# Moving unit 0's content load ahead of other transfers, and the last content products into the first thirteen chunks of maxima

### What is the reference?

```python
kv_c = x @ W_kv                      # 32 latents, RMS-normed
kv_c = kv_c * rsqrt(mean(kv_c * kv_c) + EPS) * g_kv
q_c = x @ W_q                        # 64 latents
k_content, v = heads(kv_c @ W_kdec, 8), heads(kv_c @ W_vdec, 8)
q_content = heads(q_c @ W_qdec, 8)
k_rope, q_rope = rope(heads(x @ W_krope, 32)), rope(heads(q_c @ W_qrope, 32))
q, k = concat(q_content, q_rope), concat(k_content, k_rope)
attn = softmax(causal(q @ k.T / sqrt(40)))
x = x + (attn @ v) @ W_o
...
```

### What does the change do?

On SyncE, the load of unit 0's content rows now stands after the rotary query rows of heads 0 and 1 and ahead of those of heads 2 and 3; the loads of latents 2 and 3 and of the next rotary weights stand behind them. Of piece 3 (the last of batch 1), the key product on TensorE stands behind chunk 5 of the maxima and its turn, the query product behind chunk 8; the high parts on ScalarE stand between the first and the second row of maxima, the low parts on VectorE behind the reductions of chunks 7 and 9. `high_weights(1)` comes after both rows of maxima. Piece 2 keeps its place.

```diff
--- before.py
+++ after.py
@@ -485,13 +485,14 @@
             store_content(0)
             store_content(1)
             load_rotary(0, 0, 1)
+            load_rotary(0, 1, 1)
+            load_content(0)
+            for j in range(2, HG):
+                load_rotary(0, j, 1)
             load_latents(2)
             load_latents(3)
             sp.wait_ge(wk_full, 8)
             load_rot(1)
-            load_content(0)
-            for j in range(1, HG):
-                load_rotary(0, j, 1)
             for i in (2, 3):
                 store_content(i)
 
@@ -777,11 +778,11 @@
                         act.wait_ge(ld_stk[(v - 1) % 2][j], 96 * ((v + 1) // 2))
                 act.activation(rot[a][0][:, CH * c:CH * c + CH], t1[:, i % 3, :], ACT.Copy).then_inc(h_ready, 1)
 
-            def content_high(i):
-
-                for a in range(2):
+            def content_high(i, parts=(0, 1)):
+
+                for a in parts:
                     act.wait_ge(cond, 2 * i + a + 1)
-                    if i == 2:
+                    if i >= 2:
 
                         act.wait_ge(con_st[a], 64)
                     act.activation(con_h[a][i % 2].bitcast(F32R), con_bank[a][i][:, :], ACT.Copy).then_inc(conh, 1)
@@ -798,8 +799,6 @@
                                val_bank[i][:, :].rearrange("p (t h d) -> p t h d", t=KT, h=H),
                                ACT.Copy).then_inc(vsd, 4)
             content_high(2)
-            content_high(3)
-            high_weights(1)
 
             def max_copy(v, m):
 
@@ -874,6 +873,9 @@
             for m in range((LEAD - 2) // KT):
                 max_copy(0, m)
                 max_row(0, m)
+                if m == 0:
+                    content_high(3)
+            high_weights(1)
 
 
             for b in range(B):
@@ -1029,16 +1031,16 @@
                 dve.tensor_tensor(out=kvn[RQ:RQ + RKV, c], in0=bank[4 + i][RQ:RQ + RKV, :],
                                   in1=kvc[RQ:RQ + RKV, c], op=ALU.mult).then_inc(kvnd, 1)
 
-            def content_low(i):
-
-                for a in range(2):
+            def content_low(i, parts=(0, 1)):
+
+                for a in parts:
                     dve.wait_ge(conh, 2 * i + a + 1)
                     dve.tensor_tensor(out=con_l[a][i % 2].bitcast(F32R), in0=con_bank[a][i][:, :],
                                       in1=con_h[a][i % 2], op=ALU.subtract).then_inc(conl, 1)
 
             for q in range(4, 8):
                 rotate(0, q, bank[q % 4])
-            for i in range(4):
+            for i in range(3):
                 content_low(i)
 
             dve.wait_ge(vsd, NT)
@@ -1256,6 +1258,8 @@
             for n in range(LEAD):
                 m, k = chunk_of(n)
                 row_max(0, m, k)
+                if n in (7, 9):
+                    content_low(3, ((n - 7) // 2,))
 
             first = mix(0)
 
@@ -1415,16 +1419,21 @@
 
             pe.wait_ge(gscaled, 2)
 
-            def content(i):
+            def content_k(i):
 
                 c = slice(CH * i, CH * i + CH)
                 pe.wait_ge(kvnd, i + 1)
                 pe.matmul(con_bank[0][i][:, :], wkd[kv, :], kvn[kv, c], start=True, stop=True).then_inc(cond, 1)
+
+            def content_q(i):
+
+                c = slice(CH * i, CH * i + CH)
                 pe.wait_ge(wk_free, 5 + i)
                 pe.matmul(con_bank[1][i][:, :], wqd[:, :], qcf[:, c], start=True, stop=True).then_inc(cond, 1)
 
-            content(0)
-            content(1)
+            for i in range(2):
+                content_k(i)
+                content_q(i)
             for i in range(4):
 
                 pe.wait_ge(conl, 2 * i + 1 if i < 2 else 2 * (i - 2) + 2)
@@ -1432,8 +1441,8 @@
                     mm = pe.matmul(val_bank[i][:, P * t:P * t + P], kvn[kv, CH * i + P * t:CH * i + P * t + P],
                                    wvd[kv, :], start=True, stop=True)
                 mm.then_inc(vpd, 1)
-            content(2)
-            content(3)
+            content_k(2)
+            content_q(2)
 
             def max_chunk(u, m, k):
 
@@ -1553,6 +1562,10 @@
 
                         pe.wait_ge(conl, 5)
                     turn_max(0, n // KT - 1)
+                if n == 5:
+                    content_k(3)
+                if n == 8:
+                    content_q(3)
 
 
             pe.wait_ge(conl, 8)
```

### What did one profiled run look like?

How to read it: one execution, slowest core, us unless ns; L and a number is a source line. 1 busy time by engine, 2 the same in 40 slices (tenths; PEclk the granted TensorE clock), 3 DMA queues, 4 the chain that set the end, 5 groups by cost and what they waited for, 6 DMA issues and landing times.

```text
span 563.6 us, 10165 instructions
## 1 busy us (share of the span) xinstructions
PE 506.1 (90%) x2770; PEld 309.8 (55%) x2770; DVE 378.8 (67%) x1083; ACT 306.4 (54%) x755; POOL 252.6 (45%) x428
## 2 busy tenths in 40 slices
PE   1999789999999999999889889998889789999990
PEld 1546245544545544645534444553343678999990
DVE  7351577778878878778758767887771566555652
ACT  2723143755845845846834683674376555666650
POOL 7333045336345356346226224617443036776541
PEclk9975575999999999999989999999779999999996
DMA  5059934733834735625733730558116101333113
GB/s 176 19 113 307 300 102 97 186 95 88 197 97 111 181 91 131 149 57 139 162 84 81 178 73 18 122 114 322 44 42 170 40 20 47 107 110 123 49 52 126
DMA packets 43462, 66.52 MB, mean 118 GB/s; under 512 B 14928, under 2 KB 27472, under 8 KB 43184
## 3 DMA queue, kind: packets, MB, share of 16 engines
q1 hardware_dynamic: 40400, 60.59, 41.7%
q0 software_dynamic: 2496, 5.15, 2.7%
q10 hardware_dynamic: 512, 0.13, 0.1%
HBM read 26.10 MB, written 16.99 MB: 76 GB/s over the span
## 4 chain that ended last, share of the span: by engine, by line
PE 69%; DVE 12%; issue 5%; DMA 5%; SPq 4%; ACT 3%; POOL 1%; ACTq 0%; DVEq 0%; POOLq 0%
PE bank L1452 14%; PE bank L1487 12%; PE bank L1473 11%; PE bank L1380 5%; PE bank L1688 5%; DVE m L1059 3%; DVE bank L1064 3%; PE bank L1680 3%; SPq L473 2%; PE bank L1384 2%; PE bank L1667 2%; DMA stack<-content 1%; PE bank L1668 1%; PE bank L1673 1%; PE bank L1496 1%
## 5 line engine op out<-in xcount | busy, mean ns | idle before, releaser
L829 ACT ACTIVATE probs<-bank 128x512 f32<-128x512 f32 (+3 forms) x384 | 172.5, 492 | 138.3 <-PE bank L1473 135.1
L1452 PE MATMUL bank<-stack 120*128 120x512 f32 (+2 forms) x384 | 156.3, 417 | 14.8 <-DVE m L1064 6.0
L1473 PE MATMUL bank<-stack 121*128 121x512 f32 (+2 forms) x384 | 152.7, 427 | 3.2 <-ACT probs L829 2.3
L696 POOL TENSOR_SCALAR_AFFINE_SELECT probs<-probs 128x128 f32<-128x128 f32 x256 | 73.8, 299 | 143.8 <-ACT probs L829 141.6
L1452 PEld LDWEIGHTS bank<-stack 120*128 120x128 f32 x384 | 76.8, 201 | 99.7 <-DVE m L1064 45.1
L1059 DVE TENSOR_REDUCE m<-bank 128x1 f32<-128x512 f32 x128 | 88.2, 689 | 24.5 <-PE bank L1452 23.9
L1473 PEld LDWEIGHTS bank<-stack 121*128 121x128 f32 x384 | 72.9, 197 | 49.8 <-ACT probs L829 32.1
L1064 DVE CUSTOM_DVE_ANT_0 bank<-bank,mask,m 128x128 f32<-128x128 f32 (+3 forms) x128 | 71.1, 556 | 16.8 <-PE bank L1452 7.5
L1487 PE MATMUL bank<-probs,vals 128*9 128x512 f32 (+3 forms) x768 | 81.5, 498 | 0.0
L1064 DVE CUSTOM_DVE_ANT_0 bank<-bank,mask 128x128 f32<-128x128 f32 (+3 forms) x128 | 62.4, 505 | 26.9 <-PE bank L1452 25.6
L1305 DVE TENSOR_TENSOR hid<-bank,sg 128x352 f32<-128x352 f32 x46 | 24.1, 524 | 32.5 <-ACT sg L950 30.6
(11 more groups left out here) (173 smaller groups left out, 712.3 us busy)
## 6 DMA issues: line engine op xcount, KB each, us to landing
stack<-rot_kh SPq DMA_DIRECT2D x64, 128.0 KB, 2.4
stack<-rot_qh SPq DMA_DIRECT2D x64, 128.0 KB, 2.5
stack<-content SPq DMA_DIRECT2D x16, 384.0 KB
stack<-rot_kl SPq DMA_DIRECT2D x32, 128.0 KB, 2.4
content<-probs SPq DMA_DIRECT2D x8, 512.0 KB, 5.4
stack<-rot_ql SPq DMA_DIRECT2D x32, 128.0 KB, 2.6
gu_in<-gate_up SPq DMA_DIRECT2D x8, 352.0 KB, 6.5
slot_x<-empty SPq DMA_DIRECT2D x4, 520.0 KB, 4.5
```

Of the source, the lines that this page charges most:

```text
L696: pool.affine_select(out=tri_p, in_=tri_p, compare_op=ALU.is_ge, fill=0.0, base=0, pattern=[[1, P]], channel_multiplier=-1).then_inc(maske ...
L829: act.activation(probs[c][:, j, p_off(c, kt):p_off(c, kt) + width], ST[n % len(ST)][:, at:at + width], ACT.Exp, scale=SCALE).then_inc(exp_ ...
L1452: pe.matmul(MX[n % len(MX)][:, 0:width], qs[p][0:QK, j, q0:q0 + P], ks[p][0:QK, j, k0:k0 + width], start=True, stop=True).then_inc(mx_done, 1)
L1473: pe.matmul(ST[n % len(ST)][:, 0:width], ks[p][0:QK + 1, j, P * kt:P * kt + P], qs[p][0:QK + 1, j, q0:q0 + width], start=True, stop=True). ...
```

### How long did it take before?

| what | value |
|---|---|
| median of 3 runs | 566.82 us |
| the profiled execution: own time, span | 565.46 us, 563.6 us |
| TensorE matmul busy | 506.1 us, 90% of the span |
| VectorE, ScalarE, GpSimd busy | 378.8, 306.4, 252.6 us |
| mean granted TensorE clock | 0.925 |

### What did the forecast say?

The prediction took SyncE's queue and the content load's DMA as the bound; 1.2 us less for the load, 0.6 us less wait and 1.8 us more work summed to about zero, giving 566.5 us, between 563.0 and 569.5 us.

### What happened to the run time?

Change in run time: +0.59%.

The changed kernel takes 569.19 us (median of 20 runs, 565.4 to 573.5) against 565.92 us before (20 runs, 560.98 to 570.1). The ratio is 1.0059, 95% interval 1.0033 to 1.0084: 3.3 us slower, within 1% but clear of the noise. Every ratio here leaves out the executions in a slower state, while the medians are over all of them, so a ratio is not exactly the quotient of the two medians beside it.

A forecast was written before the change was run, and what follows sets the result against it.

The forecast's parts named there:

- Where the bound lies: Ahead of the maxima: SyncE's queue and one DMA, the content load, bound the kernel, not TensorE; the load still comes last.
- freeing TensorE sooner: Ahead of the content load: TensorE is free sooner by 4 us, which buys nothing.
- The load: Content load on SyncE: issued about 0.8 us earlier, landing 0.8 to 1.5 us earlier, likeliest 1.2 us, near 61.0 us.
- The products: Piece 3's two products among the chunks of maxima: about 1.0 us each; with two subtractions, about 1.8 us added.
- the removed wait: First score's wait of 0.60 us for its row of maxima: goes away, 0.6 us less.
- The sum: Whole change: 1.2 us less for the load, 0.6 us less wait, 1.8 us more work, about zero.
- The row of maxima: Before the first score: its DMA lands sooner, as piece 3's stores are no longer issued around it.
- TensorE's own order: At the first score: TensorE's order of work, not the row of maxima, sets when it starts.
- the two subtractions: VectorE, among the chunks of maxima: 0.69 us each, partly overlapped, counted within the 1.8 us of added work.
- a clock rising earlier or later: TensorE's clock: rising a little earlier or later is worth 1 to 3 us either way, most of the range.

### Why was the prediction wrong?

**Main cause of the outcome.** The two content products of batch 1's last 512 tokens (piece 3, one for the keys and one for the queries), put among the first thirteen chunks of maxima, keep TensorE 4.0 us there at the low clock. Before, they ran while TensorE waited for the content load and cost nothing. The earlier load gives back only 1.5 us, and so the first score came 1.96 us later. With these two products alone put back ahead of the maxima, and every other part of the change kept, the kernel took 563.68 us against 565.14 us of before (ratio 0.9986) where the whole change has the ratio 1.0059; and its first score started 3.48 us earlier than the changed kernel's.

**Where the bound lies.** Right: the content load comes last ahead of the maxima, and freeing TensorE sooner buys nothing. In the changed kernel TensorE waited 5.6 us for it where it had waited 3.1 us. This step also held the right size for the one that failed: it said that moving the two products frees TensorE 4 us sooner (measured: 4.0 us, as the wait is 2.5 us longer although the load came 1.5 us sooner), which can't go with 1.0 us for each of them.

**The load.** Right in kind, a little small: issued 0.74 us earlier (0.8 forecast), first chunk of maxima 1.54 us earlier (1.2 forecast, just outside the range of 0.8 to 1.5). The rest came from the transfer, whose second half took 7.37 us to land instead of 8.13 us.

**The products: the term that failed.** The prediction took "about 1.0 us each", for 2 us of TensorE and 1.8 us of added time. The row that it rested on showed a matmul group of 2.07 us marked x2, of one source line between 57.23 us and the load. It read that as two products; it is one. The line is called once for each piece and operand, the same row has the query product of piece 3 alone, and the key product before it was a group of its own, of the same length (kernel before, timeline as above):

```profile
55.23 2.07 PE L1422 MATMUL bank<-probs,probs 32*128 32x512 f32 x2
```

The "x2" are the two matmul records into which one 512-column fp32 product falls. In the changed kernel both products stand on the chain that ended last with 2.00 us each, and the stretch from first chunk to first score grew from 8.94 to 12.44 us: 3.50 us where the prediction had 1.8 less the 0.6 us of the removed wait, 1.2 us. So the added work was 4.10 us and not 1.8 us: by the kernel with TensorE's two products put back, 3.43 us of it are the products (12.44 less 9.01 us) and about 0.67 us the subtractions on VectorE.

At the full clock (2.4 GHz) such a product does cost 1.05 us: before, at 37.55 us, with the clock granted in full, the next one started 1.05 us behind it.

```profile
37.55 1.12 PE L1422 MATMUL bank<-probs,probs 32*128 32x512 f32 x2
38.60 1.88 PE L1424 MATMUL bank<-probs 64*128 64x512 f32 x2
```

At the low one (1.2 GHz) it took 2.0 us. Repeated back to back at the low clock, four took 7.12 us, 1.78 us each. The Trainium skill, FP8 and Floating Point Precision, section TensorE Precision Notes, says that true FP32 takes four passes through the array; an estimate from it is 4 x 512 columns at 1.2 GHz, 1.71 us, and the trace agrees (0.85 us between the starts of matmul records, two to a product).

**The sum.** With the measured terms it closes at the first score: 1.54 us less for the load, 0.60 us less for the wait, 3.43 us more for the products and about 0.67 us more for the subtractions, 1.96 us later in all. The prediction had 1.2 us less for the load, 0.6 us less for a wait and 1.8 us more for the products, about zero.

**The row of maxima.** Right: with the last stores issued later and TensorE's own order slower, the first score no longer waits for its row of maxima. Whether the row itself lands sooner, as the prediction had it, is not shown: it left 65.46 us into the trace and nothing waited for it. That ScalarE's work on the next rotary weights moved behind the rows of maxima matters here. With the loads alone reordered the first chunk came 1.65 us earlier and the first score only 0.10 us, because ScalarE waited 5.8 us for those weights ahead of the copy of the maxima, and the row then took 4.81 us to land. With everything changed but TensorE's two products, the first score came 1.52 us earlier.

**VectorE's and ScalarE's share.** The prediction counted the two subtractions in with the products. With TensorE's products put back and the subtractions left in, the stretch from first chunk to first score took 9.01 us against 8.94 us before (0.60 us of which was a wait for the row of maxima), so they and the wait ahead of them cost about 0.67 us. The prediction left out one link there: ScalarE's high part of piece 3 waits for a store of piece 2 to land (1.30 us in that kernel, 1.73 us in the changed one). With the products back, this link and not TensorE's own order set the first score.

**The total, and what stays open.** The first score is 1.96 us late and the total 3.3 us (1.9 to 4.8), so the traces of the start carry the lower edge of it. How a delay of the start reaches the end isn't settled. Run four times each, the products put the first score 12.09 us behind that of before, and the total only 7.6 us (4.8 to 10.4); run twice, 5.71 us and 4.2 us (1.8 to 6.6). So part of a long delay is taken up later, while for the change itself the runs show no such part: its 1.96 us lie at the lower edge of what the end measures. The granted clock differs from execution to execution, and the time with it by more than this: over the 20 runs of the changed kernel the mean clock goes from 0.922 (569.1 and 570.4 us) to 0.946 (565.4 us). In five of the seven traces the clock, once risen, fell again some 10.2 us later for some 13.7 us; before:

```profile
86.60:100.30 13.70, 13.56 (x31) 8.36 (x32) 10.23 (x22) 6.32 (x15) 6.60 (x10) 0.50 0.55 127
```

In the trace of the changed kernel, and in that of the kernel with only the products moved, this stretch is missing. One trace of each does not show whether the change does this, and whether it shifts the low stretches was not tried. The forecast that a clock rising earlier or later is worth 1 to 3 us fits this, but the range of 563.0 to 569.5 us and the likeliest value both rested on a sum of zero. That 569.19 us still lies in this range is owed to the width given to the clock, not to the sum.

### What carries over to other kernels?

Before work is moved out of a wait, count what it costs where it lands, at the clock granted there, and count calls, not records: a group marked x2 can be one product. Hold the forecast's figures against each other: 4 us sooner for taking two products out, and 1.0 us each for putting them in, could not both be so. Work in the shadow of a transfer that still comes last is free; here taking it out made the wait longer, and nearly all of the work was paid elsewhere (3.43 of 4.0 us). A load brought forward is worth only what the next link doesn't wait for, so look at which wait ends last one step further down (here the row of maxima and the weights ahead of it on ScalarE).

### What did the runs show of the hardware?

The low level of the clock did not end while TensorE was busy without a break; in each of the seven traces it ended 2.7 to 5.5 us after the first score. The windows view of the kernel with the products four times (us, then busy us of TensorE, its weight loads, VectorE, ScalarE and GpSimd, then granted clock, DMA share, GB/s):

```profile
64.20:71.40 7.20, 7.20 (x10) 2.54 (x9) 0.42 (x2) 0.27 (x1) 0.00 (x0) 0.50 0.45 173
73.30:80.50 7.20, 7.20 (x10) 2.54 (x9) 0.87 (x5) 0.00 (x0) 0.00 (x0) 0.50 0.28 109
80.50:88.50 8.00, 7.50 (x17) 4.48 (x17) 5.36 (x17) 4.18 (x8) 1.61 (x4) 0.50 0.60 167
88.50:98.70 10.20, 8.01 (x31) 4.64 (x29) 8.87 (x21) 4.03 (x11) 5.73 (x10) 1.00 0.14 27
```

TensorE was busy through both stretches of 7.20 us, with products that contract over 32 and 64 rows, and stayed at the low level (0.50); the full level came at 88.5 us, 5.4 us after the first score at 83.14 us. In the kernel with the products back ahead of the maxima the low stretch ended at 74.9 us, also 5.4 us after the first score:

```profile
40.80:74.90 34.10, 30.80 (x70) 16.32 (x69) 14.42 (x42) 11.08 (x21) 7.77 (x9) 0.50 0.96 287
74.90:85.10 10.20, 8.00 (x31) 4.64 (x29) 8.85 (x21) 4.03 (x11) 5.71 (x10) 1.00 0.22 43
```

Before and in the changed kernel it lasted some 37.5 us, to 76.4 and 77.3 us, 5.0 and 3.6 us after the first score. The Trainium skill, TensorE: Matmul & The Clock Gate, section What's actually happening, says that the throttled level is the default and that activity releases it. The rises 2.7 to 5.5 us behind the first scores agree. The two stretches of 7.20 us, in which the profile has TensorE busy throughout and the level stays at 0.50, do not, and there the measurement decides.
